# Split stack loads, no primed semaphores, zero fill in attention, and rank steps moved to unmasked steps

## What was changed

The projection loads stack 0 after step 9 and stack 1 after step 17, where it loaded both after step 8. The zero fill goes from the projection to attention's steps 4 to 14, one transfer a step, each after the scores of the step before. The waits for the last transposed rows ahead of the idle fills are left out. Semaphores count from zero, and waits for a count of zero or less are left out. The rank steps and the two counts of the kept tokens stand in other steps, and the 64 sends begin 16 steps later. In the last unit ScalarE's queue stores two of the four heads. All other lines of the diff only take PRIME out of a wait.

```diff
-PRIME = 16
-def prime(engine, semaphores):
-    for s in semaphores:
-        engine.sem_inc(s, PRIME)
+def reach(engine, semaphore, count):
+    if count > 0:
+        engine.wait_ge(semaphore, count)
...
-        LOAD_AFTER = 2 * MC
+        LOAD_AFTER = (9, 17)
...
-                def load_stacks():
+                def load_stack(u):
 
                     for half in range(2):
-                        sp.wait_ge(stored[half], PRIME + 16 * (MC + 1))
-                    for u in range(2):
-                        for n in range(len(TERMS)):
-                            for side in range(2):
-                                load_term(sp, g, u, g.stack[u][side], side, n, g.first_in[u])
-
-                sp.wait_ge(zeroed, PRIME + 1)
-                for r in range(0, E * CAP, 4 * P):
-                    sp.dma_start(g.queues[r:r + 4 * P, :].rearrange("(p c) d -> p (c d)", c=4), zeros[:, :]).then_inc(zeros_out, 16)
-                sp.dma_start(g.answers[E * CAP:E * CAP + P, :], zeros[:, 0:D]).then_inc(zeros_out, 16)
-                sp.wait_ge(filled, PRIME + FILLS)
-                sp.wait_ge(turned_done, PRIME + 2 * B)
-                sp.wait_ge(xn_kept, PRIME + 2 * B)
+                        reach(sp, stored[half], 16 * (MC + 1))
+                    for n in range(len(TERMS)):
+                        for side in range(2):
+                            load_term(sp, g, u, g.stack[u][side], side, n, g.first_in[u])
+
+                sp.wait_ge(zeroed, 1)
+                sp.wait_ge(filled, FILLS)
...
-                            if n * MC + m == LOAD_AFTER:
-                                load_stacks()
+                            if n * MC + m in LOAD_AFTER:
+                                load_stack(LOAD_AFTER.index(n * MC + m))
...
-                sp.wait_ge(zeros_out, PRIME + 16 * (E * CT // 4 + 1))
...
-                prime(pool, primed)
...
-TALLY_AT = {(0, 4 * 2 + 1): COUNT_ABOVE, (0, 4 * 5 + 1): RANK_TIES, (0, 4 * 8 + 1): TOTAL_TIES, (1, 4 * 5 + 1): RANK_KEPT,
-            (1, 4 * 8 + 1): TOTAL_KEPT}
-RANK_STEPS = {3: "need", NS + 1: "kept", 2 * NS: "slots", 2 * NS + 3: 0, 2 * NS + 6: 1}
-SCANS = {(0, 10): TOTAL_TIES, (1, 10): TOTAL_KEPT}
-SEND_AT = 2 * NS + 8
+TALLY_AT = {(0, 4 * 2 + 1): COUNT_ABOVE, (0, 4 * 5 + 1): RANK_TIES, (0, 4 * 8 + 1): TOTAL_TIES, (2, 4 * 0 + 1): RANK_KEPT,
+            (2, 4 * 2 + 1): TOTAL_KEPT}
+RANK_STEPS = {4: "need", NS + 4: "kept", 2 * NS + 4: "slots", 3 * NS + 4: 0, 3 * NS + 5: 1}
+SCANS = {(0, 10): TOTAL_TIES, (2, 3): TOTAL_KEPT}
+ZERO_AT = 4
+SEND_AT = 3 * NS + 8
...
+                def zero_rows(n):
+                    if n < E * CT // 4:
+                        sp.dma_start(g.queues[4 * P * n:4 * P * (n + 1), :].rearrange("(p c) d -> p c d", c=4),
+                                     zeros[:, :].unsqueeze(1).broadcast_to([P, 4, D])).then_inc(zeros_out, 16)
+                    else:
+                        sp.dma_start(g.answers[E * CAP:E * CAP + P, :], zeros[:, :]).then_inc(zeros_out, 16)
...
+                    if 0 <= u * NS + s - ZERO_AT <= E * CT // 4:
+                        reach(sp, scoreT_done, 4 * (u * NS + s))
+                        zero_rows(u * NS + s - ZERO_AT)
...
+                            for h in range(2 if i * QUADS + done == B * QUADS - 1 and qc else 4):
+                                keep_head(sp, row, q, h, qc)
...
+                sp.wait_ge(queue_zero, 1)
                 slots(sp, slot)
...
+                    if n == 0:
+                        reach(pool, zeros_out, 16 * (E * CT // 4 + 1))
...
+                act.wait_ge(out_copied, 2 * B * QUADS)
+                for h in range(2, 4):
+                    keep_head(act, B - 1, QUADS - 1, h, 1)
```

More of the change, by code:

```diff
@@ L198, in psum @@
             return ctx.enter_context(nc.psum_tensor(name, shape, F32))
-        primed = g.spent = []
+        g.spent = []
         def sem(name):
-            primed.append(ctx.enter_context(nc.semaphore(name)))
-            return primed[-1]
+            g.spent.append(ctx.enter_context(nc.semaphore(name)))
+            return g.spent[-1]
         def two(name, shape, dt=F32):
@@ L410, in _ @@
             def _(pe):
-                pe.wait_ge(router_in, PRIME + 16)
+                pe.wait_ge(router_in, 16)
                 for c in range(KC):
@@ L414, in _ @@
                                         g.ident[0:E, 0:E]).then_inc(rw_turned, 1)
-                pe.wait_ge(rw_done, PRIME + 1)
+                pe.wait_ge(rw_done, 1)
                 def turn(n, s):
-                    pe.wait_ge(xn_done, PRIME + (n + 1) * TPC)
-                    pe.wait_ge(xnT_done, PRIME + n - 1)
+                    reach(pe, xn_done, (n + 1) * TPC)
+                    reach(pe, xnT_done, n - 1)
                     for t in range(TPC):
@@ L446, in query_key @@
                     if m == 0:
-                        pe.wait_ge(xlo_done, PRIME + (n + 1) * KC)
-                    pe.wait_ge(wlo_done, PRIME + m // KC + 1)
-                    pe.wait_ge(lo_done, PRIME + k - 1)
+                        reach(pe, xlo_done, (n + 1) * KC)
+                    pe.wait_ge(wlo_done, m // KC + 1)
+                    reach(pe, lo_done, k - 1)
                     cols = slice((m % KC) * P, (m % KC + 1) * P)
@@ L465, in values @@
                     if k == 0:
[L466 removed]
+                        pe.wait_ge(wlo_done, 3)
                     if n and t % 2 == 0:
[L468 removed]
+                        reach(pe, v_kept, 2 * n - 1 + t // 2)
                     for c in range(KC):
@@ L500, in _ @@
             def _(act):
-                act.wait_ge(filled, PRIME + 3)
+                act.wait_ge(filled, 3)
                 def root(n, s):
-                    act.wait_ge(var_done, PRIME + (n + 1) * TPC)
+                    reach(act, var_done, (n + 1) * TPC)
                     nc.scalar.activation(std[s][:, :], mv[s][:, :, 1], ACT.Sqrt, bias=eps[:, 0:1]).then_inc(std_done, 1)
                 def copy_rows(n, i, s):
-                    act.wait_ge(turned_done, PRIME + n + 1)
-                    act.wait_ge(logits_done, PRIME + n - 1)
-                    act.wait_ge(turned_kept, PRIME + n - 1)
+                    act.wait_ge(turned_done, n + 1)
+                    reach(act, logits_done, n - 1)
+                    reach(act, turned_kept, n - 1)
                     nc.scalar.copy(xnT[s][:, :, :], turned[s][:, :, :]).then_inc(xnT_done, 1)
@@ L528, in high_rows @@
                 def high_rows(n):
-                    act.wait_ge(turned_kept, PRIME + n + 1)
-                    act.wait_ge(v_done, PRIME + 2 * (n - 1))
+                    act.wait_ge(turned_kept, n + 1)
+                    reach(act, v_done, 2 * (n - 1))
                     nc.scalar.copy(xhi[n % 2][:, :, :], turned_all[:, :, chunk(n // 2, n % 2)]).then_inc(xhi_done, 1)
                 def keep_values(n, half):
-                    act.wait_ge(v_done, PRIME + 2 * n + half + 1)
+                    act.wait_ge(v_done, 2 * n + half + 1)
                     two_tiles = slice(2 * half, 2 * half + 2)
@@ L574, in normalise @@
                 def normalise(n, i, s):
-                    dve.wait_ge(std_done, PRIME + n + 1)
+                    dve.wait_ge(std_done, n + 1)
                     nc.vector.reciprocal(rstd[s][:, :], std[s][:, :]).then_inc(rstd_step, 1)
                     first = n * (NEWTON + 1)
-                    dve.wait_ge(rstd_step, PRIME + first + 1)
+                    dve.wait_ge(rstd_step, first + 1)
                     nc.vector.tensor_tensor(newt[s][:, :], rstd[s][:, :], rstd[s][:, :], ALU.mult).then_inc(rstd_step, 1)
-                    dve.wait_ge(rstd_step, PRIME + first + 2)
+                    dve.wait_ge(rstd_step, first + 2)
                     nc.vector.scalar_tensor_tensor(out=newt[s][:, :], in0=mv[s][:, :, 1], scalar=EPS, in1=newt[s][:, :],
                                                    op0=ALU.add, op1=ALU.mult).then_inc(rstd_step, 1)
-                    dve.wait_ge(rstd_step, PRIME + first + 3)
+                    dve.wait_ge(rstd_step, first + 3)
                     nc.vector.tensor_scalar(newt[s][:, :], newt[s][:, :], -0.5, 1.5, ALU.mult, ALU.add).then_inc(rstd_step, 1)
-                    dve.wait_ge(rstd_step, PRIME + first + 4)
+                    dve.wait_ge(rstd_step, first + 4)
                     nc.vector.tensor_tensor(rstd[s][:, :], rstd[s][:, :], newt[s][:, :], ALU.mult).then_inc(rstd_step, 1)
-                    dve.wait_ge(rstd_step, PRIME + first + 5)
-                    dve.wait_ge(xn_kept, PRIME + n - 1)
-                    dve.wait_ge(turned_done, PRIME + n - 1)
+                    dve.wait_ge(rstd_step, first + 5)
+                    reach(dve, xn_kept, n - 1)
+                    reach(dve, turned_done, n - 1)
                     for t in range(TPC):
@@ L636, in _ @@
                 low_rows(1)
-                dve.wait_ge(logits_done, PRIME + 2 * B)
+                reach(dve, logits_done, 2 * B)
```

(79 more changed lines are left out.)

339 lines of the change are left out of this document (164 added, 175 removed).

## What the kernel has to compute

```python
xn = layernorm(x)
# layer 0: causal attention, 16 heads of 16, then a mixture of 8 experts, 2 for each token
q, k, v = xn @ Wq, xn @ Wk, xn @ Wv
s = softmax(mask(q @ k.T / 4)) @ v @ Wout
probs = softmax(xn @ router_w.T); topw, topi = top_k(probs, 2)
# each expert takes at most capacity = 1.25 * 4096 / 8 = 640 tokens, by weight; its rank gives the slot
disp = zeros(8, 640, 256).at[expert, rank].set(xn[token])
eo = (silu(disp @ wg) * (disp @ wu)) @ wd
x = x + s * silu(gather_and_weigh(eo))
# layer 1: a linear recurrence over the tokens, and a gated feed-forward with integer weights
xn = layernorm(x)
x = x + recurrence(xn) * silu(ffn(xn))
```

## The kernel as it stood

| | before |
|---|---|
| median of 3 runs | 1313.24 us (1312.51 to 1317.35) |
| the profiled execution | 1307.45 us, its span 1305.6 us |
| mean granted TensorE clock | 0.955 |
| busy share of the span | TensorE 92%, VectorE 72%, ScalarE 53%, GpSimd 24% |
| first store of projection parts issued | 66.2 us |
| stack 0 and stack 1 loads of the projection issued | 82.1 to 90 us |
| attention begins and ends | about 169 to 626 us |
| zero fill of the experts' queues | 10 transfers of 512 KB, 6.7 us from issue to landing, one more of 128 KB |

### Profiler output for the unedited kernel

How to read it: one execution, slowest core, us unless ns; L and a number is a source line. 1 busy time by engine, 2 the same in 40 slices (tenths; PEclk the granted TensorE clock), 3 DMA queues, 4 the chain that set the end, 5 groups by cost and what they waited for, 6 DMA issues and landing times. The chain is left out here.

```text
span 1305.6 us, 22967 instructions
## 1 busy us (share of the span) xinstructions
PE 1198.9 (92%) x8126; PEld 891.0 (68%) x8126; DVE 940.6 (72%) x2397; ACT 693.8 (53%) x1446; POOL 312.6 (24%) x407
## 2 busy tenths in 40 slices
PE   5978978999999999999699999999998799999997
PEld 5966733333333333333699999999988678888886
DVE  7776977899999999880365555555652678888874
ACT  3432346777787787887345455445553533333332
POOL 0000133366663121421000000000001744444110
PEclk7698968999999999999799999999998899999999
DMA  8298574344654635401414532453243412222100
GB/s 302 46 250 272 196 150 94 60 94 95 151 120 88 158 67 87 78 14 30 167 58 172 182 112 91 170 186 113 90 134 133 118 41 69 66 66 65 33 17 33
DMA packets 84370, 145.85 MB, mean 112 GB/s; under 512 B 13188, under 2 KB 48966, under 8 KB 84144
## 3 DMA queue, kind: packets, MB, share of 16 engines
q1 hardware_dynamic: 78112, 130.73, 36.4%
q0 software_dynamic: 6144, 13.65, 3.9%
HBM read 92.68 MB, written 52.30 MB: 111 GB/s over the span
## 5 line engine op out<-in xcount | busy, mean ns | idle before, releaser
L1243 ACT ACTIVATE probs<-scoreT 128x512 f32<-128x512 f32 (+3 forms) x768 | 328.6, 495 | 107.0 <-PE scoreT L1190 97.7
L1190 PEld LDWEIGHTS scoreT<-qst,kst 64*128 64x128 f32 x720 | 118.7, 186 | 198.0 <-ACT probs L1243 188.2
L1190 PE MATMUL scoreT<-qst,kst 64*128 64x512 f32 (+1 forms) x720 | 230.5, 410 | 18.7 <-ACT probs L1243 17.2
L153 PE MATMUL score<-kst,qst 62*128 62x512 f32 (+1 forms) x720 | 240.5, 415 | 5.3 <-POOLq L67 4.6
L164 DVE CUSTOM_DVE_ANT_0 score<-score,queue 128x128 f32<-128x128 f32 (+2 forms) x480 | 226.5, 509 | 26.1 <-PE score L153 25.2
L166 DVE TENSOR_REDUCE rowmax<-score 128x1 f32<-128x512 f32 x240 | 162.0, 685 | 11.1 <-PE score L153 9.7
L1169 PE MATMUL outps<-probs,vst 128*17 128x512 f32 (+3 forms) x1536 | 163.4, 498 | 6.2 <-POOL probs L1100 3.1
L1100 POOL TENSOR_SCALAR_AFFINE_SELECT probs<-probs 128x512 f32<-128x512 f32 x128 | 81.5, 637 | 253.2 <-ACT probs L1243 253.0
L153 PEld LDWEIGHTS score<-kst,qst 62*128 62x128 f32 x720 | 120.0, 190 | 10.1 <-issue 4.9
L1650 DVE TENSOR_TENSOR hlo<-hidden,hhi 128x320 fp32r<-128x320 f32 x128 | 71.6, 559 | 76.3 <-ACT hhi L1587 76.3
L1587 ACT CAST hhi<-hidden 128x320 fp32r<-128x320 f32 x128 | 58.9, 460 | 124.7 <-DVE hidden L1646 124.7
(11 more groups left out here) (297 smaller groups left out, 3134.0 us busy)
## 6 DMA issues: line engine op xcount, KB each, us to landing
qk_parts<-parts SPq DMA_DIRECT2D x32, 512.0 KB, 4.4
qst<-qk_parts SPq DMA_DIRECT2D x90, 128.0 KB, 9.1
kst<-qk_parts SPq DMA_DIRECT2D x90, 128.0 KB, 9.9
fresh<-in_L_ffn_wg SPq DMA_DIRECT2D x8, 1024.0 KB, 6.9
fresh<-in_L_ffn_wu SPq DMA_DIRECT2D x8, 1024.0 KB, 8.7
raw<-in_L_ffn_wd SPq DMA_DIRECT2D x8, 1024.0 KB, 11.4
queues<-zeros SPq DMA_DIRECT2D x10, 512.0 KB, 6.7
queue<-queues SPq DMA_DIRECT2D x8, 640.0 KB, 4.9
```

Source lines behind the costliest of these rows:

```text
L153: return nc.tensor.matmul(bank[:, 0:wide], stack[0][part, pair, qt * P:(qt + 1) * P], stack[1][part, pair, k0:k0 + wide], start=True, stop ...
L1190: nc.tensor.matmul(place(u, m)[:, low:BANK], stack(u)[1][part, pair, j * P:(j + 1) * P], stack(u)[0][part, pair, qc * BANK + low:(qc + 1) ...
L1243: nc.scalar.activation(probs[s % 3][:, h, off:BANK], place(u, m)[:, off:BANK], ACT.Exp).then_inc(exp_done, 1)
```

## Timing with the edit

New time over old: 0.9846, so faster.

The changed kernel took 1294.97 us (median of 4 runs, 1291.45 to 1298.72) beside 1315.3 us for the kernel before (median of 4, 1312.51 to 1317.79). The ratio is 0.9846 with a 95% interval of 0.9808 to 0.9885: 15 to 25 us less. The profiled execution of the changed kernel was its slowest, 1298.72 us, and that of before was quicker than its timed runs, so the two traces differ by only 8.7 us of span.

What follows compares the result with a forecast made beforehand. Projection was taken as paced by transfers where SyncE's queue is behind, attention as balanced between engines. Gains of 9 to 12, 5 and 5 to 6 us, less 1 to 3, were summed as about 20: 1293 us, range 1281 to 1305.

Steps and rivals of the forecast that it cites:

- The stall behind the loads: Projection: splitting the gather removes some 8 of ScalarE's 9.4 us wait and most of 4 us clock loss; 9 to 12 off.
- slower case: Zero writes delay attention units 1 and 2, stack 1 gather stalls projection at step 24: about 1320 us; slower's chance 0.04.
- The first stack was to come up to 3 us later: Projection: loading stack 0 one step later costs TensorE's first wait, 5.2 us before, up to 3 us back.
- the clock, priced at 4 us: Projection: clock at 0.57 and 0.50 in two windows after the waits costs 4 us, most of which goes.
- The zero fill, 1 to 3 us back: Attention's first steps: 5 MB of zeros beside output stores, ahead of the third stack's load, with SyncE waits, cost 1 to 3 us.
- The rank step that held up the mask: Attention: moving it to step 4 removes TensorE's 2.5 us wait and about 10 us at half clock; 5 us off.
- The priming, 5 to 6 us with the stores: Stage starts: about 2.8 us into experts, 1 us for each of two others, about 1 us from stores; 5 to 6 together.
- The two heads' stores on ScalarE's queue, put at 1 us: Last attention row: storing two heads from ScalarE's queue brings that stage's end forward by about 1 us.

## Looking back

### Why the prediction was right in its sum, and where its terms missed

**The main cause.** SyncE's queue in the projection no longer puts 3 MB of loads for both stacks ahead of the stores that free the step buffers. Before, ScalarE waited 9.4 us for the value rows' store at step 16; after, that wait is gone and 2.8 us stand at step 24. With both stacks' loads put back together the changed kernel took 1302.38 us in place of 1294.97, and a wait of 7.0 us was back. With the split alone on the kernel before it took 1307.34 us in place of 1314.31. By the ratios of timed runs this is the largest part: the four parts, each changed alone, gave 9 us (the split), 4 (priming left out), 2 (the rank steps) and 1 (the zero fill and the waits), by the medians 7, 7, 1 and 1. In the traces three parts are of like size: the projection is 8.1 us shorter (151.5 for 159.6 us to its last parts activation), and the split makes 3.4 us of it (undone) to 4.6 (alone); the rank step beside the masks makes 5.4 us, and the priming of semaphores 4.8 over three block starts.

**The stall behind the loads, 9 to 12 us off: right in kind, too high in the trace.** The prediction gave these 9 to 12 us to the split of the loads. The whole projection gained 8.1 us, and the split itself 3.4 to 4.6, less than half. Three sizes were off. The 9.4 us wait did go at step 16, but 2.8 us of wait came at step 24, behind the second stack's load; the prediction had no such small remainder, only a stall of 10 us in its slower case. The first stack was to come up to 3 us later, for it is loaded one step later; with the split alone the wait for it grew by 0.6 us (5.8 for 5.2), and in the changed kernel it came sooner, 4.8 us, as the queue was further ahead: the load was issued at 80.9 us and not at 82.1. And the clock, priced at 4 us, didn't come back whole. It is 1.00 in the windows from 110 to 120 us where it was 0.57 and 0.50, but in the run with the split alone it was low earlier, 0.69 from 100 to 110 us where it had been 0.98. So with a wait of 9.4 us gone, step 16's activation began only 3.9 us sooner. In timed runs the split is worth 7 to 9 us alone and 7 to 12 when undone, nearer to the forecast.

**The zero fill, 1 to 3 us back: the cost wasn't there, and a gain beside it was missed.** The prediction priced only the fill's cost in attention, and left out that the change also drops SyncE's two waits for the last transposed rows, at which the queue had stood from 29.9 to 47.8 us. Zero fill and waits changed alone took 3.0 us out of the projection, since SyncE's first store of projection parts went out at 56.4 us and not at 66.2, and the wait for the first stack fell from 5.2 to 3.1 us. That the waits and not the fill did it is argued from the queue's times; no run separates them. In attention no engine waited for the fill, and a transfer of 512 KB landed in 3.6 us where it had taken 6.7 in the projection. The timed effect of these two alone was 1 us with an interval from 4 less to 2 more. The 8.1 us of the projection are thus 4.6 from the split alone and 3.0 from the zero fill and waits alone, and 0.5 unassigned.

**The rank step that held up the mask, 5 us off: right in the trace.** TensorE had waited 2.5 us for a mask and then ran at 0.50 for some 10 us. The stretch of attention from its first copy of outputs to the copy before the last took 408.1 to 408.2 us in all three traces with the steps moved, and 411.5 to 413.6 us in all five with the steps where they were. The difference of 3.3 to 5.4 us lies wholly between the second and the fifth copy (37.1 to 37.2 us for 40.4 to 42.6), where the pause was. The load of the third stack, the other candidate, runs in both at a DMA share over 1, and with the steps moved the clock stays at 1.00. In timed runs the part is worth 1 to 2 us alone (interval 5 less to 2 more) and 3 to 8 us when it is undone in the changed kernel; what it gives in the mean of runs stays open within that.

**The priming, 5 to 6 us with the stores: right but for the stores.** Into experts it was 2.7 us (7.6 to 4.9), into attention 1.1 (19.2 to 18.1), and into finish 1.0, where the time from the last copy of answer rows to the first cast went from 3.6 to 2.6 us. Counting from zero alone gave 4 us in time by the ratio (interval 9 less to none) and 7 by the medians. The two heads' stores on ScalarE's queue, put at 1 us, gave nothing: the hand-over takes 5.0 us without them and 4.9 with them.

**Why the sum came out well.** The parts in the trace add up to 8.1 + 1.1 + 5.4 + 2.7 + 1.0 = 18.3 us. The forecast was 20, though its own terms add up to 16 to 22 with their middle at 19, and the medians differ by 20.3. In the trace the split was put 4 to 9 us too high and the stores 1 us; against that, 3 us came from the zero fill and the two waits, which the prediction had not counted, and the fill's cost of 1 to 3 us was subtracted where there was none. These misses cancel in part, so the closeness of the sum is partly luck and says less than the parts.

**Where the trace's other 10 us went.** The two profiled spans differ by only 8.7 us. In the changed kernel's trace the last half unit of attention took 22.0 us against 15.6, with the clock at 0.50 from 595 to 605 us, finish took 303.3 against 301.0, and experts 1.2 us more than before without the hand-overs. For the half unit this isn't the change: among eight traces that stretch takes 15.6 us in four, 19.1 or 19.2 in two and 22.0 in two, and the kernel with only the zero fill and the two waits changed, which does nothing there, also had 22.0. TensorE had been busy for 4.95 of the 5 us from 585, at 1.00, before the clock fell; the kernel before was as busy at the same place (4.95 of the 5 us from 600), and there the clock stayed at 1.00. The Trainium skill ("TensorE: Matmul & The Clock Gate", What's actually happening) describes the gate's window as free-running, so that where a kernel lands in it varies. The traces agree so far as the clock fell at these instructions in some kernels (22.0 us) and not in others (15.6 us); no run here shows the gate itself.

**What stays open.** The split of the loads is worth more in time (7 to 9 us alone, 7 to 12 when undone) than in the projection's length (4.6 and 3.4 us). One profile for each kernel can't tell whether the rest is a clock that falls less often later on or the spread of the runs: the kernel before alone ranged from 1304.4 to 1320.7 us in 45 runs, and in the traces the time from experts' first transpose to finish's first cast, in which only a hand-over of 1 us was changed, was 371.5 to 376.3 us.

### What to carry to other kernels

On an in-order queue a bulk load costs what is queued behind it: look for the store that frees a buffer, and put only the load that is needed next ahead of it. A wait in that queue that isn't needed makes everything behind it late: here, as far as the queue's times tell, one left at 47.8 us was still felt in a load issued at 82 us. On a side engine put long work into steps where nothing is due from it soon, and when a kernel's traces differ in stretches that no change touches, compare by stretches and trust many timed runs for the total.

### What was not expected of the hardware

The recorded clock was wrong for a whole stretch in three traces. From 20 to 50 us the records show 0.50 in five traces and 1.00 in three, and the work is the same. The kernel before, and below it the changed kernel with the rank steps back:

```profile
20.00:50.00 30.00, 30.00 (x146) 30.00 (x144) 23.52 (x91) 15.50 (x21) 0.00 (x0) 0.50 0.49 193
```

```profile
20.00:50.00 30.00, 30.00 (x145) 30.00 (x144) 23.05 (x91) 14.93 (x20) 0.00 (x0) 1.00 0.22 39
```

The matmuls themselves tell which level they ran at. The router takes 16 matmuls of 8 columns at a time. TensorE's timeline (start, length of the group) shows two such groups in the kernel before, recorded at 1.00 and at 0.50, and below them the first one in the kernel with the stacks split alone, recorded at 1.00:

```profile
15.50 1.85 PE L430 MATMUL lps<-rwT,fresh 128*128 128x8 f32 x16
...
20.47 3.42 PE L430 MATMUL lps<-rwT,fresh 128*128 128x8 f32 x16
```

```profile
15.70 3.42 PE L429 MATMUL lps<-rwT,fresh 128*128 128x8 f32 x16
```

The second group takes 3.42 us in all eight traces, and from 20 to 50 us one such matmul takes 353 ns in all of them. The first takes 1.85 to 1.92 us in the five with 0.50 later on and 3.42 us in the three with 1.00, though all eight records say 1.00 there. So by these lengths TensorE ran from 20 to 50 us at the lower level in all eight, and the records of three traces don't show it: a mean granted clock is compared with another only after a look at such lengths.

GpSimd's increments are cheap one by one and not together: 35 of them lie between 627.0 and 629.7 us at the start of experts, nearly 80 ns apart, though each is recorded with 17 ns.
